# Patch pairs j and 98 + j, residual rows stored by round, attention weights in the patch ring

**Profiler page.** One profiled execution on the slowest core, in us unless ns is written; L12 is line 12 of the kernel. 1 busy time (PEld: TensorE's weight loads), 2 busy tenths in 40 slices (PEclk: granted clock), 3 DMA queues, 4 the chain that ended last, 5 costly groups with the idle time before them and its releaser, 6 DMA issues.

```text
span 1930.0 us, 35904 instructions
## 1 busy us (share of the span) xinstructions
PE 1798.4 (93%) x12250; PEld 1249.4 (65%) x12250; DVE 1407.0 (73%) x4210; ACT 739.0 (38%) x1800; POOL 1005.0 (52%) x702
## 2 busy tenths in 40 slices
PE   6878779999999999999999999999938999999998
PEld 3444446666666666666666666666627888888887
DVE  6888825777778778778777778777765777576664
ACT  4666613332333333333333333333313443444444
POOL 0000047677777777777776777777731222254442
PEclk9777779999999999999999999999978999999999
DMA  8999740000000000000000000000026565578765
GB/s 342 411 392 392 287 130 22 24 31 28 28 31 28 29 31 28 29 31 29 28 31 28 28 31 28 29 31 28 25 58 231 182 198 180 181 235 249 222 211 183
DMA packets 134836, 228.64 MB, mean 118 GB/s; under 512 B 35472, under 2 KB 103065, under 8 KB 134528
## 3 DMA queue, kind: packets, MB, share of 16 engines
q1 hardware_dynamic: 118704, 204.48, 31.2%
q0 software_dynamic: 14592, 20.88, 3.3%
q10 hardware_dynamic: 1360, 1.00, 0.2%
HBM read 181.11 MB, written 36.59 MB: 113 GB/s over the span
## 4 chain that ended last, share of the span: by engine, by line
PE 72%; DVE 9%; issue 2%; SPq 1%; DMA 1%; POOL 1%; ACT 0%; ACTq 0%; DVEq 0%; POOLq 0%
PE pj L770 19%; PE pj L778 10%; PE ffn_o L1712 10%; PE s_bank L840 8%; PE m_bank L874 7%; PE ffn_h L1695 7%; PE o_bank L854 5%; PE ffn_h L1699 4%; DVE att_rot L1133 3%; DVE prob L1261 2%; DVE att_lst L1231 2%; PE ffn_x L1683 1%; DVE att_row L1234 1%; POOL att_rot L1059 0%; DMA att_sin_t<-in_c_sin 0%
## 5 line engine op out<-in xcount | busy, mean ns | idle before, releaser
L1051 POOL TENSOR_TENSOR att_swapped<-att_swapped,att_sin_t 128x784 f32<-128x784 f32 x192 | 355.0, 1849 | 411.0 <-ACT att_swapped L964 410.2
L1059 POOL TENSOR_TENSOR att_rot<-att_rot,att_swapped 128x784 f32<-128x784 f32 x192 | 355.6, 1853 | 66.0 <-DVE att_rot L1133 60.5
L770 PE MATMUL pj<-att_x,att_wqk 128*128 128x392 f32 x768 | 299.5, 513 | 10.3 <-DMA att_sin_t<-in_c_sin 10.3
L964 ACT ACTIVATE att_swapped<-pj 128x784 f32<-128x784 f32 x192 | 158.0, 823 | 374.9 <-PE pj L778 293.4
L840 PEld LDWEIGHTS s_bank<-att_rot 64*128 64x128 f32 (+1 forms) x3072 | 211.6, 162 | 60.2 <-issue 9.5
L1808 POOL DMA_INDIRECT out<-ffn_y,ffn_token x105 | 106.1, 1010 | 256.2 <-DVE ffn_y L1558 240.0
L1782 ACT ACTIVATE xT<-ffn_h,xT 128x256 f32<-128x256 f32 (+1 forms) x342 | 130.7, 459 | 260.5 <-PE ffn_h L1699 259.4
L1143 DVE TENSOR_TENSOR att_sm<-s_bank,att_mask 128x528 f32<-128x528 f32 x192 | 135.7, 707 | 119.8 <-PE s_bank L840 112.9
L840 PE MATMUL s_bank<-att_rot 64*128 64x196 f32 (+1 forms) x3072 | 211.3, 276 | 5.4 <-POOL att_rot L1059 5.4
L1712 PE MATMUL ffn_o<-xT 128*128 128x192 f32 x1260 | 215.5, 327 | 0.1
L1133 DVE TENSOR_TENSOR att_rot<-pj,att_cos_t 128x784 f32<-128x784 f32 x192 | 186.0, 969 | 39.2 <-ACT att_swapped L964 37.8
(11 more groups left out here) (192 smaller groups left out, 2729.9 us busy)
## 6 DMA issues: line engine op xcount, KB each, us to landing
tok_patches<-in_patches SPq DMA_DIRECT2D x98, 768.0 KB, 7.3
xT<-in_w SPq DMA_DIRECT2D x114, 576.0 KB
att_x<-xT SPq DMA_DIRECT2D x32, 392.0 KB, 2.8
h_rows<-tok_hs SPq DMA_DIRECT2D x98, 96.5 KB, 6.7
xT<-dispatched SPq DMA_DIRECT2D x48, 196.0 KB, 2.5
att_hres<-h_rows SPq DMA_DIRECT2D x32, 193.0 KB
xT<-in_b SPq DMA_DIRECT2D x57, 96.0 KB
ffn_fix_rows<-dispatched SPq DMA_DIRECT2D x24, 196.0 KB, 2.6
```

Source lines behind the costliest of these rows:

```text
L770: ins = pe.matmul(out(side), lhs(side, slice(0, 128), 1 - side, side), rhs(side, slice(0, 128), 1 - side, side), start=first, stop=not first)
L964: act.activation(swapped[:, n % 2].rearrange("p t i n -> p t (i n)"), pj[QK_SLOT[n]][:, ::-1, 0:2 * N], ACT.Copy).then_inc(qk_swapped, 1)
L1051: pool.tensor_tensor(swapped[:, n % 2], swapped[:, n % 2], sin_t[:, n % 2].unsqueeze(2).broadcast_to([128, 2, 2, N]), ALU.mult).then_inc(q ...
L1059: pool.tensor_tensor(dst, dst, swapped[:, n % 2], ALU.add).then_inc(qk_rotated, 1)
```

**Starting point.**

- time, median of 3 runs: 1931.37 us (1930.88 to 1931.81)
- profiled execution, its own time: 1931.93 us
- its span: 1930.0 us
- PE, PEld busy: 1798.4 us (93%), 1249.4 us (65%)
- DVE, ACT, POOL busy: 1407.0 (73%), 739.0 (38%), 1005.0 us (52%)
- chain that ended last: PE 72%, DVE 9%, issue 2%, DMA 1%

**Reference program.**

```python
x_patched = x.reshape(B, C, Nh, ps, Nw, ps).transpose(0, 1, 2, 4, 3, 5).reshape(B, C, N, ps * ps)
decoded = einsum('bcnp,nfp->bcnf', x_patched, decode_weights) + decode_biases   # weights of each patch position
h = einsum('bcnf,nc->bnf', decoded, merge_weights) + merge_biases
h = h + attention(layernorm(h))   # 6 heads, xPos rotary on Q and K, causal decay mask, no softmax,
                                  # group norm of the outputs, times silu(x @ Wg), @ Wo
h = h + experts(layernorm(h))     # switch routing over 8 experts with a capacity, gelu, times the probability
```

**Change tried.**

- Pair j holds tokens j and 98 + j, so the seven pairs of a round are seven neighbouring tokens in each half of the partitions. `h_rows` is laid out image first.
- The rows of a round are kept in `hs`, now two rounds deep, and stored by two DMAs (64 partitions, 7 rows of 772 bytes each in one piece of 5.4 KB) in the third step of the round after next; the last round is stored in three parts. ScalarE's copy into `hs` waits for the store of two rounds before.
- Five patch loads, not four, are issued ahead of the bias.
- The patch ring is allocated outside of `tokenize`, and most of `attend`'s weights and small tables lie in its slots. The three Q and K tables are loaded once pair 2 of the last round is multiplied, into slots 0 to 2; the other weights at the start of `attend`, behind both `x` loads.
- At the edge to `experts` the search tables are loaded ahead of the empty rows, the first group's row number is read ahead of the waits, and its biases are loaded after its rows.
- All three blocks end without GpSimd's drain.

```diff
+class AttentionWeights:
+    def __init__(self, ctx, nc, ring):
...
+        self.wqk, self.cos_t = part(0, 0, 2 * NP, 3, 128), part(0, 18 * NP * 128 // 3, 2, N)
+        self.sin_t, self.wo = part(2, 0, 2, 2, N), part(2, 4 * N, NP, E + D)
+        self.wv = part(3, 0, 3, H * DV + E)
...
+    def load_qk(self, sp, a):
+        self.load(sp, a, "Wqk", self.wqk, self.qk_in)
+        self.load(sp, a, "c_cos", self.cos_t, self.qk_in)
+        self.load(sp, a, "c_sin", self.sin_t, self.qk_in)
+    def load_others(self, sp, a):
+        self.load(sp, a, "Wv", self.wv[:, :, 0:H * DV], self.others_in)
+        self.load(sp, a, "c_mask", self.mask, self.others_in)
+        self.load(sp, a, "Wg", self.wg, self.others_in)
+        self.load(sp, a, "Wo", self.wo[:, :, E:], self.others_in)
...
-        hs = sb("hs", [128, RING, D + 1])
+        hs = sb("hs", [128, 2, RING, D + 1])
-        block = ctx.enter_context(nc.Block())
+        block = ctx.enter_context(nc.Block(no_gpsimd_drain=True))
...
-            def store(j, s):
-                sp.dma_start(h_dram.rearrange("(j u) b f -> j (u b) f", u=2)[bass.ds(j, 1)].rearrange("o x f -> (o x) f"),
-                             hs[:, s]).then_inc(h_out[s], 16)
+            def store(r, first, last):
+                sp.wait_ge(rooted, r * RING + last)
+                for u in range(2):
+                    at = u * HALF + r * RING
+                    sp.dma_start(h_dram[:, at + first:at + last], hs[u * B:(u + 1) * B, r % 2, first:last]).then_inc(h_out[r % 2], 16)
...
-            load(1, 1)
-            load(2, 2)
-            load(3, 3)
+            for s in range(1, 5):
+                load(s, s)
...
-            for r in range(3, ROUNDS):
-                for s in range(RING):
-                    refill(r, s)
-                    store_rooted(*before(r - 1, s, 2))
...
+            for r in range(1, ROUNDS):
                 for s in range(RING):
                     refill(r, s)
+                    if r > 1 and s == 2:
+                        store(r - 2, 0, RING)
+            store(ROUNDS - 2, 0, RING)
+            sp.wait_ge(multiplied, (ROUNDS - 1) * RING + 3)
+            early.load_qk(sp, a)
+            parts = ((0, 3), (3, 5), (5, RING))
+            for first, last in parts:
+                store(ROUNDS - 1, first, last)
...
             def copy_h(r, s):
                 act.wait_ge(multiplied, r * RING + (s + 1))
-                if later(r):
-                    act.wait_ge(h_out[s], r * 16)
+                if r >= 2 and s == 0:
+                    act.wait_ge(h_out[r % 2], r // 2 * 32)
...
-                    dst = xT.rearrange("p c b (i u) -> p c u b i", u=2)[:, c, :, :, bass.ds(r * RING + s, 1)]
+                    dst = xT.rearrange("p c b (u i) -> p c u b i", u=2)[:, c, :, :, bass.ds(r * RING + s, 1)]
...
             load_x(0, 0)
-            for t, name in qk_loads:
-                load_flat(t, name, qk_weights_in)
             load_x(1, 1)
+            early.load_others(sp, a)
             for t, name in loads:
                 load_flat(t, name, weights_in)
...
+            sp.wait_ge(x_in[1], 16 * (PAIRS // 2))
+            first.load_tables(sp, a)
             mark_empty(sp, range(0, E // 2))
             sp.wait_ge(pairs_planned, 1)
+            r = first.row_of(sp, groups, 0)
             first.load_weights(sp, a, groups, 0)
-            first.load_tables(sp, a)
             sp.wait_ge(filled, 16 * (E + 1))
             sp.wait_ge(rows_out, 64 * PAIRS)
-            first.load_rows(sp, z_dram, groups, 0)
+            first.load_rows(sp, z_dram, r, 0)
+            first.load_biases(sp, a, groups, 0)
```

More of the change, by code:

```diff
@@ L38 @@
 PARTS = 3
+PIXELS, WEIGHTS = 2 * C * KC * B, 2 * KC * D
 ROUNDS = HALF // RING
@@ L177, in rsqrt, with part, load @@
         chain.link(dve.scalar_tensor_tensor(out=y, in0=t, scalar=1.5, in1=y, op0=ALU.add, op1=ALU.mult))
-def tokenize(nc, a, h_dram, bias_dram, xT):
+class AttentionWeights:
+    def __init__(self, ctx, nc, ring):
+        def part(slot, at, *shape):
+            n = math.prod(shape)
+            assert at + n <= (RING - slot) * ring.shape[2]
+            dims = " ".join("abcd"[:len(shape)])
+            flat = ring[:].rearrange("p s x -> p (s x)")[:, slot * ring.shape[2] + at:slot * ring.shape[2] + at + n]
+            return flat.rearrange(f"p ({dims}) -> p {dims}", **dict(zip("abcd", shape)))
+        self.qk_in, self.others_in = (ctx.enter_context(nc.semaphore(name)) for name in ("qk_weights_in", "weights_in"))
+        self.wqk, self.cos_t = part(0, 0, 2 * NP, 3, 128), part(0, 18 * NP * 128 // 3, 2, N)
+        self.sin_t, self.wo = part(2, 0, 2, 2, N), part(2, 4 * N, NP, E + D)
+        self.wv = part(3, 0, 3, H * DV + E)
+        self.mask = part(3, 3 * (H * DV + E), H, WIDE)
+        self.wg = part(3, 3 * (H * DV + E) + H * WIDE, 2, 3, 128)
+        self.block64, self.earlier = part(0, 2696, 128), part(0, 2824, 128)
+        self.expert, self.pick = part(0, 2952, 4, E), part(0, 2984, 4, E)
+        self.gst = part(0, 3016, NP, 2, 6)
+        self.tid = part(2, 1384, NT)
+        self.rank, self.z = part(3, 5880, 4, E), part(3, 5912, 4, E)
+        self.ez, self.swb, self.lst = part(3, 5944, 4, E), part(3, 5976, 4, E), part(3, 6008, 4, 6)
+        self.sw = part(3, 6032, ND, E)[0:DC]
+        self.gate = part(3, 3 * (H * DV + E) + H * WIDE + 768, 2, NP, 2, N)
+    def load(self, sp, a, name, dst, signal):
+        dims = " ".join("abcd"[:len(dst.shape) - 1])
+        sizes = dict(zip("abcd", dst.shape[1:]))
+        sp.dma_start(dst, a[name].rearrange(f"p ({dims}) -> p {dims}", **sizes)).then_inc(signal, 16)
+    def load_qk(self, sp, a):
[7 more added lines that the diff above has]
+        self.load(sp, a, "Wo", self.wo[:, :, E:], self.others_in)
@@ L182, in tokenize @@
+def tokenize(nc, a, h_dram, bias_dram, xT, patches, early):
     with ExitStack() as ctx:
@@ L187, in sem @@
             return ctx.enter_context(nc.semaphore(name))
-        PIXELS, WEIGHTS = 2 * C * KC * B, 2 * KC * D
-        patches = sb("patches", [128, RING, PIXELS + WEIGHTS])
         pix = patches[:, :, 0:PIXELS].rearrange("p s (u c q) -> p s u c q", u=2, c=C)
@@ L217, in tokenize @@
         brow_in = [sem(f"tok_brow_in{s}") for s in range(RING)]
-        h_out = [sem(f"tok_h_out{s}") for s in range(RING)]
+        h_out = [sem(f"tok_h_out{i}") for i in range(2)]
         bias_made, bias_kept = sem("bias_made"), sem("bias_kept")
@@ L258, in _ @@
                 load_bias(s, s)
-                if s >= 4:
+                if s >= 5:
                     load(s, s)
@@ L265, in refill @@
                 load_bias(r * RING + s, s)
[L267 to L271, removed]
+            for r in range(1, ROUNDS):
                 for s in range(RING):
                     refill(r, s)
-                    if r > 1 or s >= 2:
-                        store_rooted(*before(r - 1, s, 2))
-            for r in range(3, ROUNDS):
-                for s in range(RING):
-                    refill(r, s)
[L279 to L285, removed]
+                    if r > 1 and s == 2:
[6 more added lines that the diff above has]
+                store(ROUNDS - 1, first, last)
+            for i in range(2):
+                sp.wait_ge(h_out[i], 32 * (ROUNDS // 2 + i * (len(parts) - 1)))
         @block.gpsimd
@@ L306, in copy_h @@
                 act.wait_ge(multiplied, r * RING + (s + 1))
-                if later(r):
-                    act.wait_ge(h_out[s], r * 16)
-                act.activation(hs[:, s, 0:D], banks[HB[s]][:, 0:D], ACT.Copy).then_inc(h_copied, 1)
+                if r >= 2 and s == 0:
+                    act.wait_ge(h_out[r % 2], r // 2 * 32)
+                act.activation(hs[:, r % 2, s, 0:D], banks[HB[s]][:, 0:D], ACT.Copy).then_inc(h_copied, 1)
             def root(r, s):
                 act.wait_ge(counted, r * RING + (s + 1))
-                act.activation(hs[:, s, D:D + 1], mv[:, s, 1:2], ACT.Sqrt, bias=eps[:]).then_inc(rooted, 1)
+                act.activation(hs[:, r % 2, s, D:D + 1], mv[:, s, 1:2], ACT.Sqrt, bias=eps[:]).then_inc(rooted, 1)
             def copy_xt(r, s):
@@ L382, in count @@
                 dve.wait_ge(h_copied, r * RING + (s + 1))
-                chain.link(dve.bn_stats(st[:, s], hs[:, s, 0:D]), alone)
+                chain.link(dve.bn_stats(st[:, s], hs[:, r % 2, s, 0:D]), alone)
                 dve.bn_aggr(mv[:, s], st[:, s]).then_inc(counted, 1)
@@ L387, in normalize @@
                 dve.wait_ge(rooted, r * RING + (s + 1))
-                dve.reciprocal(rs[:, s:s + 1], hs[:, s, D:D + 1]).then_inc(inverted, 1)
+                dve.reciprocal(rs[:, s:s + 1], hs[:, r % 2, s, D:D + 1]).then_inc(inverted, 1)
                 dve.wait_ge(inverted, r * RING + (s + 1))
-                dve.tensor_scalar(xn[:, s], hs[:, s, 0:D], mv[:, s, 0:1], rs[:, s:s + 1],
+                dve.tensor_scalar(xn[:, s], hs[:, r % 2, s, 0:D], mv[:, s, 0:1], rs[:, s:s + 1],
```

(58 more changed lines are left out.)

**Effect.** The edit hardly moved the run time (-0.28%).

| | before | after |
|---|---|---|
| time, median of 20 runs each | 1931.68 us (1929.72 to 1935.65) | 1926.29 us (1922.99 to 1930.85) |
| ratio of after to before, 95% interval | | 0.9972 (0.9965 to 0.9978) |
| span of the profiled execution | 1930.0 us | 1924.2 us |
| packets of the main DMA queue | 118704 | 107152 |

A forecast was written before the change was run, and what follows sets the result against it. The prediction took VectorE to pace the patch stage and the Q and K table wait to bound the first edge. Minus 5 there and about minus 1.5 for smaller items gave minus 6.5: 1925 us, range 1918.5 to 1931.

The forecast's parts named there:

- That VectorE sets the pace of the patch stage and larger pieces of the residual rows are worth 0: Patch stage: VectorE's merge idles only 2.6 us, no load is late, so larger residual-row pieces gain 0.
- The scattered copies into xT: Patch stage: the new token order leaves their number and stride unchanged, counted as 0.
- That the patch stage counts 0 as a whole: Patch stage: larger residual-row pieces and the new token order were each counted as 0.
- That the first projection starts near 245 instead of 250.24, minus 5: First edge, into attention: early Q and K tables let TensorE's projection start near 245, minus 5 us.
- That only the x loads are left to wait for: First edge: with Q and K tables loaded during the last round, only x remains to wait for.
- the estimate: First edge: the first x load, at the head of the queue, lands after 2.5 to 4 us.
- That the other weights, loaded later, add nothing: Attention: other weights have less time to arrive but 1.7 MB less ahead of them, so nothing added.
- That the row number read ahead, the later biases and the drains are worth 1.5 us together: Block edges: these three save about 1.5 us together, an estimate without a profile row of its own.
- The strongest counter-case: Patch stage: loads queue behind 0.68 MB store bursts; 1.2 us lost in each of 12 rounds gives 1939 us.

**Why the time was forecast almost to the microsecond, and the sum was not right.**

Forecast were 1925 us, measured 1926.29 (0.9972 of before). The forecast's direction, range and size held, but four terms of its sum did not. That the time came within 1.3 us of the forecast is luck: the errors cancel.

The main cause of the gain is two things that add up within the intervals. **The drain at the end of the last block**: without it the kernel before alone went from 1931.85 to 1927.25 us, and with it put back the changed kernel went from 1926.29 to 1929.88. In every trace the stretch from the last scatter to the end of the span is 6.9 us with the drain and 2.4 to 2.5 without. **The Q and K tables loaded during the last round**: with them loaded at the start of attention again the changed kernel took 1929.93 us. With both put back it took 1935.42, slower than before, so nothing else in the change gains on balance.

- *That VectorE sets the pace of the patch stage and larger pieces of the residual rows are worth 0:* right. VectorE's merge has the same 2.6 us of idle time, and with 772-byte instead of 5.4 KB pieces, all else changed, the kernel took 1926.46 us against 1926.29, although its stores landed after 8.9 us at the median instead of 6.2. DMA engines that are nearly full were no limit. The scattered copies into xT took 420 ns after 419. The Trainium skill, page "DMA: Bandwidth & Descriptors", section "Specifications", puts the least size for line rate at 512 bytes, and both sizes lie above it; the equal times do not test that, as nothing waited for these stores.
- *That the patch stage counts 0 as a whole:* this step failed; its end moved from 241.06 to 242.47 us. Five patch loads instead of four went out ahead of the bias rows, and the first product started at 16.86 us instead of 15.49 (15.9 to 17.0 in the five traces with five loads ahead, 15.2 to 15.5 in the three with four). GpSimd's write of the bias had landed by 13.8 to 14.3 us in all eight, when SyncE issued the read of the first row; from there to the first product it took 1.4 us with four loads ahead and 2.0 to 2.8 with five. The Trainium skill, page "DMA: Bandwidth & Descriptors", section "Issuing engines are not separate DMA queues", says that transfers share the same 16 engines whoever issues them; no run here shows whether that or SyncE's own queue held the row up, as SyncE issues both the patch loads and this read. With four loads ahead in the changed kernel the edge came at 241.11, so between these two traces the late start was carried to the end. It is not the start alone, though: with only the last drain put back the first product started at 15.87, and the edge still came at 242.41. There VectorE was 0.98 us ahead of the changed kernel at the 92nd of the 98 pairs and 0.30 at the last; TensorE's granted clock was 0.50 from 228 to 237 us, against 0.69 to 0.88 (windows of 3 us). The rest I read from traces only. Against the kernel before, VectorE's last operation ends 0.56 us later (240.04 after 239.48), and the stretch from there to the edge is longer: 1.6 to 1.7 us with the old stores and 2.4 to 2.8 in the kernels with the new ones. There SyncE issues four stores for the last four pairs until 240.27 us, one behind the other, against 238.82 for the last single store before, and then waits 1.6 us for them to land. That was not tried by itself.
- *That the first projection starts near 245 instead of 250.24, minus 5:* from the edge to the projection 5.4 us were won, but from a later edge, so it starts at 246.27: minus 4.0, and 3.7 by the time of the run with the tables put back. That only the x loads are left to wait for failed in detail. The first x load took 2.9 us, inside the estimate, and was there at about 245.4, but VectorE's memsets at the start of attention ended at 246.18 and released TensorE. In the trace before they ended at 244.76, hidden under the table's wait to 250.19.
- *That the other weights, loaded later, add nothing:* held. No engine waits for a load between 246 and 330 us, and attention took 0.3 us longer from the first projection to the first of its last four output projections.
- *That the row number read ahead, the later biases and the drains are worth 1.5 us together:* this is the term that was mis-sized most. The last drain alone is 3.9 to 4.4 us. From the end of attention's last output projection to the first product of the experts it took 1456.34 - 1428.18 = 28.2 us before and 1455.24 - 1426.85 = 28.4 after (28.2 and 29.4 in the two traces with the old edge, 28.3 to 28.7 in the six with the new): reading ahead and the other loads' order bought nothing that shows. The profile before did hold the clue: its last scatter starts at 1923.11 and the span ends at 1930.0, a stretch for which the forecast had no row.
- *Not in the forecast at all:* about 2 us lost to TensorE's clock at the end of attention, described below.

In the two profiled executions the account closes on the 5.8 us between the spans: first projection -4.0, attention +0.3, the clock at its end +2.3, the edge to the experts +0.2, the experts -0.3, the end of the span -4.4, which sums to -5.9 with the rounding. The strongest counter-case, patch loads late behind bursts of stores, did not happen: ScalarE's first channel still never waits between 60 and 180 us, and patch loads landed after 7.0 us at the median, as before.

**What to carry to other kernels.**

Read the stretch between the last useful instruction and the end of the span as a stage of its own: no work of the kernel runs beside it, and here it held as much as moving 1.7 MB of loads ahead of a block. When a wait at an edge is taken away, look in the old trace for what ran hidden beneath it, since that becomes the new wait. Before sending one more load ahead, ask which small transfer that gates the first instruction will queue behind it: here, in a stage that one engine paces, 1.3 us of late start were still there at its end.

**What the runs showed of the hardware that was not expected.**

TensorE's clock at the end of attention came back at different moments although the stretch before is alike to 0.01 us: from the start of the first of the last four groups to the third it is 19.40 us in the kernel before and 19.39 in the changed one. TensorE does twelve multiplies, waits 0.86 us and does twelve more, all this after 10.28 us of waiting in the kernel before and 10.27 in the changed one. The windows that cover the second twelve (busy times by engine, granted clock, DMA share, GB/s), before and then after:

```profile
1424.00:1427.00 3.00, 2.14 (x11) 1.58 (x11) 1.05 (x4) 0.00 (x0) 0.00 (x0) 0.89 0.00 0
1427.00:1430.00 3.00, 1.44 (x12) 0.89 (x10) 1.73 (x7) 0.00 (x0) 0.00 (x0) 1.00 0.00 0
```

```profile
1421.00:1424.00 3.00, 2.14 (x7) 1.53 (x7) 1.05 (x4) 0.00 (x0) 0.00 (x0) 0.50 0.00 0
1424.00:1427.00 3.00, 2.84 (x9) 1.70 (x7) 0.12 (x1) 0.00 (x0) 0.00 (x0) 0.53 0.00 0
```

The granted share 0.50 is 1.2 GHz, 1.00 is 2.4 GHz. In all six kernels that have the change or most of it, the second twelve took 4.03 to 4.35 us; in the kernel before, and in that kernel without its last drain, 2.28. The six start them between 1421.07 and 1429.99 us, the two at 1424.81 and 1425.90, so it is not the time since the start alone. With one profile of each kernel, and no run that changes only this, the cause stays open. Nor is it shown that these 2.1 us are what the rest of the change costs. With drain and tables both put back the kernel took 3.1 us more than the kernel before. In its trace the first projection is 1.1 us later, the first of the four groups 3.1 and the end of the fourth 5.8, so another 2.0 us were lost inside attention; and that execution, at 1937.82 us, was the slowest of its eleven.
